# Relation rows gathered by DMA for one tile in four, a softmax in pairs of heads, another order of loads, and a bias fill in place of a table copy

**Profile.** The page is one execution under the profiler, slowest core; times in us unless marked ns, Lnnn a source line. Parts: engine busy times, 40 slices in busy tenths (PEclk is TensorE's granted clock), DMA queues, the critical chain, the costliest instruction groups (busy, mean ns, idle before and its releaser), DMA issues. The chain is left out here.

```text
span 2507.8 us, 49421 instructions
## 1 busy us (share of the span) xinstructions
PE 2070.9 (83%) x14363; PEld 1691.6 (67%) x14363; DVE 1929.8 (77%) x7755; ACT 1330.2 (53%) x3166; POOL 1229.8 (49%) x1416
## 2 busy tenths in 40 slices
PE   3777777689997777669997079992899999999998
PEld 2555555489996777647775079992677777777776
DVE  4999999978885777779987957672877777777774
ACT  1899999923332454568885000000465666656565
POOL 2764444167746776277760037775433333333332
PEclk9999999989998899879998579996899999999999
DMA  3888888666748999655551045662333333333321
GB/s 90 263 256 242 243 243 245 189 203 198 200 148 246 300 299 294 212 155 163 161 162 34 8 127 179 204 211 95 122 102 108 108 103 112 102 113 103 107 100 51
DMA packets 354022, 413.95 MB, mean 165 GB/s; under 512 B 51578, under 2 KB 235278, under 8 KB 353754
## 3 DMA queue, kind: packets, MB, share of 16 engines
q1 hardware_dynamic: 316186, 340.50, 42.7%
q0 software_dynamic: 34496, 69.37, 11.0%
q10 hardware_dynamic: 3072, 0.92, 0.2%
HBM read 264.11 MB, written 179.90 MB: 177 GB/s over the span
## 5 line engine op out<-in xcount | busy, mean ns | idle before, releaser
L1746 PEld LDWEIGHTS p_y<-w,g_T 128*128 128x128 f32 x3136 | 365.4, 192 | 46.4 <-issue 24.2
L1746 PE MATMUL p_y<-w,g_T 128*128 128x128 f32 x3136 | 365.8, 275 | 0.0
L1764 ACT ACTIVATE nT<-p_n 128x512 f32<-128x512 f32 x98 | 58.6, 598 | 563.0 <-PE p_n L1754 563.0
L1739 PE MATMUL p_f<-nT,w 128*128 128x512 f32 x784 | 355.2, 596 | 0.0
L1729 POOL TENSOR_TENSOR rstd<-var,minus_half 128x4 f32<-128x4 f32 x98 | 113.5, 1158 | 450.1 <-ACT res L1777 449.9
L548 POOL DMA_INDIRECT x_dst<-in_x_dram,idx x196 | 191.7, 978 | 227.2 <-DMA edge_x<-x_dst 145.3
L1771 ACT ACTIVATE g_T<-p_f,bf 128x512 f32<-128x512 f32 x392 | 266.8, 681 | 32.2 <-PE p_f L1739 32.1
L902 POOL DMA_INDIRECT h_src<-h_table,idx x196 | 191.6, 978 | 100.5 <-issue 56.7
L1131 POOL DMA_INDIRECT x_src<-x_rows,idx x196 | 185.3, 946 | 109.2 <-issue 53.7
L1739 PEld LDWEIGHTS p_f<-nT,w 128*128 128x128 f32 x784 | 142.3, 192 | 142.2 <-issue 142.2
L1550 POOL DMA_INDIRECT x_rows<-xv,idx x196 | 196.9, 1004 | 78.6 <-issue 56.6
(11 more groups left out here) (309 smaller groups left out, 5613.0 us busy)
## 6 DMA issues: line engine op xcount, KB each, us to landing
xs<-x_rows SPq DMA_DIRECT2D x98, 512.0 KB, 3.6
x_in<-in_x_dram SPq DMA_DIRECT2D x98, 256.0 KB, 3.9
h_table<-h_rows SPq DMA_DIRECT2D x98, 256.0 KB
x_rows<-x_in SPq DMA_DIRECT2D x98, 256.0 KB, 2.8
out_dram<-res SPq DMA_DIRECT2D x98, 256.0 KB, 2.2
x_rows<-x_rows SPq DMA_DIRECT2D x50, 500.0 KB
edge_x<-x_dst SPq DMA_DIRECT2D x98, 128.0 KB, 3.1
h_own<-edge_x SPq DMA_DIRECT2D x49, 256.0 KB, 4.7
```

Of the source, the lines that this page charges most:

```text
L1739: e.matmul(p_f[ch][:], w_1[:, ch * P:(ch + 1) * P], nT[:, g % 2, :], start=True, stop=True).then_inc(f_prod, 1)
L1746: mm = e.matmul(p_y[g % 2][:, a * D:(a + 1) * D], g_T[:, g % 2, ch, a * P:(a + 1) * P], w_2[:, ch, :], start=(ch == 0), stop=(ch == FCH - 1))
```

**Starting point.**

| | before |
|---|---|
| median of 3 runs | 2508.52 us |
| the profiled execution, its own time | 2509.51 us |
| its span | 2507.8 us |
| PE busy | 2070.9 us (83%) |
| DVE busy | 1929.8 us (77%) |
| ACT busy | 1330.2 us (53%) |
| POOL busy | 1229.8 us (49%) |
| DMA | 413.95 MB, mean 165 GB/s |

**Task.**

```python
def _layer(h, e_h, src, dst, iso_mask, norm, W_r, W_sl, W_el):
    self_msg = jnp.where(iso_mask[:, None], h @ W_el, h @ W_sl)
    msg = (e_h + h[src]) @ W_r
    agg = jax.ops.segment_sum(msg, dst, num_segments=h.shape[0])
    return rrelu(agg * norm + self_msg)
...
h = _layer_norm(x, g1, b1)
q, k, v = h @ Wq + bq, h @ Wk + bk, h @ Wv + bv       # 8 heads of 16
e = jnp.sum(q[d_all] * k[s_all], axis=-1) / np.sqrt(HD)   # the edges and one loop per node
m = segment_max(e, d_all); p = jnp.exp(e - m[d_all]); alpha = p / segment_sum(p, d_all)[d_all]
agg = segment_sum(alpha[:, :, None] * v[s_all], d_all)
agg = jnp.where(deg[:, None, None] > 0, agg, 0)
x = x + agg @ Wo + bo
x = x + gelu(_layer_norm(x, g2, b2) @ W1 + bf1) @ W2 + bf2
...
x = _layernorm(x + L0(x))     # L0: _layer twice, e_h = rel_embed[edge_type]
x = _layernorm(x + L1(x))     # L1: the attention and the feed-forward part above
```

**Patch.**

- Layer 0: the first tile of each group takes its relation rows from an indirect gather of the relation table (49 gathers, issued during dense), and its source rows into a buffer of their own; TensorE makes one-hot products for three tiles instead of four. Of the first 16 groups (before: 6), the source rows of the other tiles are gathered during dense. The one-hot comparison and the message sum are each split in two instructions.
- Layer 1: the half of the table that held a copy of x1 is filled with the output bias, from SBUF; weighted writes the attention rows plus bias there, with ScalarE; ffn adds the two halves.
- Softmax: the logits are turned in four pairs of heads; scans of 512 elements read PSUM, a second scan backwards gives the maximum or the sum of a whole segment; segments over several rows are joined by a scan over [8, 196]; the division is made in weighted, in the layout of that stage, in seven batches.
- Prepare: source and type numbers are loaded on ScalarE's queue, ahead of weights and vectors; the vectors come as rows and are turned by TensorE.

```diff
-    EARLY = 6
+    EARLY = 16
+    assert GE + EARLY * (GT - 1) <= NG
...
-                    for t, a in ((dst_i, dst), (src_i, src), (type_i, edge_type_200)):
-                        e.dma_start(t[0:FULL, :], a[0:FULL * W].rearrange("(q i) -> q i", i=W)).then_inc(edges_in, 16)
-                        e.dma_start(t[FULL:Q, 0:REST], a[FULL * W:E].rearrange("(q i) -> q i", i=REST)).then_inc(edges_in, 16)
+                    e.dma_start(dst_i[0:FULL, :], dst[0:FULL * W].rearrange("(q i) -> q i", i=W)).then_inc(edges_in, 16)
+                    e.dma_start(dst_i[FULL:Q, 0:REST], dst[FULL * W:E].rearrange("(q i) -> q i", i=REST)).then_inc(edges_in, 16)
...
+                    e.wait_ge(filled, 8)
+                    for t, a in ((src_i, src), (type_i, edge_type_200)):
+                        e.dma_start(t[0:FULL, :], a[0:FULL * W].rearrange("(q i) -> q i", i=W)).then_inc(edges_in, 16)
+                        e.dma_start(t[FULL:Q, 0:REST], a[FULL * W:E].rearrange("(q i) -> q i", i=REST)).then_inc(edges_in, 16)
+                    e.wait_ge(edges_in, 10 * 16)
+                    for n, a in enumerate((L1_gnn_g1, L1_gnn_b1, L1_gnn_g2, L1_gnn_b2, L1_gnn_bv, L1_gnn_bq, L1_gnn_bk)):
+                        e.dma_start(vec_rows[n:n + 1, :], a.rearrange("(a p) -> a p", a=1)).then_inc(vec_rows_in, 16)
+                    e.dma_start(vec_rows[7:VECS, :], L1_gnn_bf1.rearrange("(c p) -> c p", p=P)).then_inc(vec_rows_in, 16)
                     for n, a in enumerate((L1_gnn_Wv, L1_gnn_Wq, L1_gnn_Wk)):
                         e.dma_start(w_vqk[:, n * D:(n + 1) * D], a).then_inc(loaded, 16)
-                    for n, a in enumerate((L1_gnn_g1, L1_gnn_b1, L1_gnn_g2, L1_gnn_b2)):
-                        e.dma_start(gcol[:, n:n + 1], a.rearrange("(p a) -> p a", a=1)).then_inc(loaded, 16)
                     e.dma_start(bf2_rows[:], L1_gnn_bf2.partition_broadcast(P)).then_inc(loaded, 16)
-                    for n, a in enumerate((L1_gnn_bv, L1_gnn_bq, L1_gnn_bk)):
-                        e.dma_start(vecs[:, n:n + 1], a.rearrange("(p a) -> p a", a=1)).then_inc(loaded, 16)
                     e.dma_start(bo_rows[:], L1_gnn_bo.partition_broadcast(P)).then_inc(loaded, 16)
...
+                    e.wait_ge(vec_rows_in, 8 * 16)
+                    e.transpose(p_att[:, 2 * P:2 * P + VECS], vec_rows[:], ident[0:VECS, 0:VECS]).then_inc(vec_turned, 1)
+                    e.wait_ge(vec_cols_ready, 1)
+                    e.wait_ge(loaded, 8 * 16)
...
-                        if m < EARLY * GT:
-                            e.indirect_dma_start(out=x_src[:, m, :], out_offset=None, in_=x,
-                                                 in_offset=bass.IndirectOffsetOnAxis(ap=idx[:, SRC, m:m + 1], axis=0))\
+                        if m < GE:
+                            t = m * GT
+                            e.indirect_dma_start(out=e_h[:, t, :], out_offset=None, in_=L0_gnn_rel_embed,
+                                                 in_offset=bass.IndirectOffsetOnAxis(ap=idx[:, TYPE_ID, t:t + 1], axis=0))\
+                                .then_inc(early_in, 16)
+                        elif m - GE < EARLY * (GT - 1):
+                            t = (m - GE) // (GT - 1) * GT + 1 + (m - GE) % (GT - 1)
+                            e.indirect_dma_start(out=e_h[:, t, :], out_offset=None, in_=x,
...
-                            e.dma_start(both_table[n * RUN:(n + 1) * RUN, X2, :], both_table[n * RUN:(n + 1) * RUN, X1, :]).then_inc(copied, 16)
+                            e.dma_start(both_table[n * RUN:(n + 1) * RUN, ATT, :].rearrange("(p a) d -> p a d", a=RUN_ROWS),
+                                        bo_rows[0:RUN // RUN_ROWS, :].unsqueeze(1).to_broadcast([RUN // RUN_ROWS, RUN_ROWS, D])).then_inc(filled, 16)
...
-                        for g in range(EARLY, GE):
-                            k = g - EARLY
-                            if k >= AHEAD:
-                                e.wait_ge(msg_ready, g - AHEAD + 1)
-                            for t in range(g * GT, (g + 1) * GT):
+                        for g in range(GE):
+                            wait(e, msg_ready, g - AHEAD + 1)
+                            t = g * GT
+                            e.indirect_dma_start(out=x_first[:, g % AHEAD, :], out_offset=None, in_=x,
+                                                 in_offset=bass.IndirectOffsetOnAxis(ap=idx[:, SRC, t:t + 1], axis=0))\
+                                .then_inc(gathered[g % AHEAD], 16)
...
+                            if g < EARLY:
+                                continue
+                            for t in range(g * GT + 1, (g + 1) * GT):
...
-                            for j in range(GT):
+                            for j in range(GT - 1):
...
-                                ins = e.tensor_scalar(onehot[:, g % 2, half, :].rearrange("p (q i) -> p q i", q=2),
-                                                      rows[:, g % RN, :, 0:W], rel_id[:, half:half + 1], None, ALU.is_equal)
...
+                                e.tensor_scalar(onehot[:, g % 2, half, 0:P], row_of(g, 1, TYPE), rel_id[:, half:half + 1], None, ALU.is_equal)
+                                ins = e.tensor_scalar(onehot[:, g % 2, half, P:GROUP - P], rows[:, g % RN, 1, 0:W],
+                                                      rel_id[:, half:half + 1], None, ALU.is_equal)
...
+                            e.tensor_tensor(msg[:, g % 2, 0, :], x_first[:, g % AHEAD, :], e_h[:, g * GT, :], ALU.add)
+                            e.tensor_tensor(msg[:, g % 2, 1:GT, :].rearrange("p j d -> p (j d)"), p_rel[g % 2][:, 0:GROUP - P],
+                                            e_h[:, g * GT + 1:(g + 1) * GT, :].rearrange("p j d -> p (j d)"), ALU.add).then_inc(msg_ready, 1)
...
-                    chain(e.tensor_tensor(both[:], self_logit, edge_logit, ALU.max))
-                    e.tensor_tensor_scan(flat(top[:]), flat(gap_prev[:]), flat(both[:]), -LOW, ALU.add, ALU.max)
-                    chain(e.tensor_tensor_scan(flat(top_next[:])[:, ::-1], flat(gap_next[:])[:, ::-1], flat(both[:])[:, ::-1], -LOW,
-                                               ALU.add, ALU.max))
-                    e.tensor_copy(sides[:, 0, :], top_next[:, :, 0])
-                    e.tensor_copy(sides[:, 1, :], top[:, :, W - 1]).then_inc(sides_ready, 1)
...
-                    chain(e.reciprocal(flat(top[:]), flat(top[:])))
-                    e.tensor_tensor(weight, weight, top[:], ALU.mult).then_inc(alpha_ready, 1)
-                    chain(e.tensor_tensor(top[:], top[:], over_heads(done_t), ALU.mult))
-                    e.tensor_tensor(self_weight, self_weight, top[:], ALU.mult).then_inc(alpha_ready, 1)
...
+                    def largest_to_here(n):
+                        e.wait_ge(both_turned, n + 1)
+                        e.tensor_tensor_scan(flat(run[:, n, :, :]), flat(gap_prev[:]), bank(TURN_BOTH, n)[0:Q, :], -LOW,
+                                             ALU.add, ALU.max).then_inc(ran, 1)
+
+                    def largest(n):
+                        e.wait_ge(ran, n + 1)
+                        e.tensor_tensor_scan(flat(top[:, pair(n), :])[:, ::-1], flat(gap_next[:])[:, ::-1],
+                                             flat(run[:, n, :, :])[:, ::-1], -LOW, ALU.add, ALU.max).then_inc(top_ready, 1)
+
+                    def gaps(n):
+                        e.wait_ge(top_turned, n + 1)
+                        for first in (HEADS, 0):
+                            row = turned_rows(logits, first + 2 * n)
+                            e.tensor_tensor(row, row, bank_columns(TURN_TOP, n), ALU.subtract).then_inc(gap_ready, 1)
+
+                    def sum_to_here(n):
+                        e.wait_ge(weight_turned, n + 1)
+                        e.wait_ge(top_ready, n + 1)
+                        e.tensor_tensor_scan(flat(run[:, n, :, :]), flat(keep_prev[:]), bank(TURN_WEIGHT, n)[0:Q, :], 0.0,
+                                             ALU.mult, ALU.add).then_inc(ran, 1)
+
+                    def sum_of_all(n):
+                        e.wait_ge(ran, PAIRS + n + 1)
+                        e.tensor_tensor_scan(flat(total[:, pair(n), :])[:, ::-1], flat(keep_next[:])[:, ::-1],
+                                             flat(run[:, n, :, :])[:, ::-1], 0.0, ALU.mult, ALU.max).then_inc(total_ready, 1)
+
+                    def add_others(n, s):
+                        for h in (2 * n, 2 * n + 1):
+                            e.scalar_tensor_tensor(out=total[:, h, :], in0=(in_first, in_last)[s][:], scalar=other_sum[:, s, h:h + 1],
+                                                   in1=total[:, h, :], op0=ALU.mult, op1=ALU.add).then_inc(fixed, 1)
...
+                    largest_to_here(0)
+                    e.wait_ge(link_ready, 2)
+                    e.tensor_scalar(link[:], link[:], -1.0, LOW, ALU.add, ALU.mult).then_inc(link_ready, 1)
+                    largest_to_here(1)
+                    largest(0)
```

(135 more changed lines are left out.)

307 lines of the change are left out of this document (173 added, 134 removed).

**After the run.** Slower: a run takes 1.4% more time than it did.

The changed kernel takes 2543.72 us (median of 8 runs, 2538.77 to 2553.18) against 2508.35 us for the kernel before on the same chip. The ratio is 1.0144 with a 95% interval of 1.0127 to 1.016: slower by 35 us.

The account below looks back on a forecast made before the run. The prediction took the bound to differ by stage, such as DVE's chain in softmax, TensorE in layer 0 and Pool's gathers in layer 1. Sum: 2508.5 - 52 - 18 + 3 - 10 - 8 = 2423 us, between 2400 and 2448.

Parts of the forecast that it names:

- layer 1 shortens by 8 us: Layer 1: the copy's reads go, Pool's 196 gathers (248 us in a row) stay; only Pool's few waits and the tail shorten.
- The strongest way to the other side: Layer 1: bias fill writes from SBUF slower than the copy, backs up the queue, some 90 us longer; 2520 us; slower 0.02.
- Softmax: Softmax, up to weighted's first product: DVE's chain of 105 us becomes about 53 us with scans of 512 elements; minus 52 us.
- Layer 0: Layer 0, bound by TensorE: 196 fewer instructions are 22 us, but DVE comes near the new period; minus 18 us.
- Dense: Dense: its 73 additional gathers fit Pool's idle time; 3 us charged for their DMA traffic.
- Prepare: Prepare: edge numbers arrive about 10 us sooner with two queues and no single-element vectors ahead; minus 10 us.
- Weighted: Weighted: keeps its 196 scatters, so no change.

**Why the prediction was wrong.**

Forecast were 2423 us, between 2400 and 2448, and faster with a chance of 0.96; measured were 2543.7 us, 1.4% slower than before.

**The step that failed: layer 1 shortens by 8 us, because Pool's gathers stay and only reads are taken away.** It lengthened by 124.8 us, from 302.2 to 427.0 us, and this is the main cause of the outcome. The forecast treated the fill as the copy with its reads taken away. But the fill has another shape, 125 by 8 rows instead of 1000 rows, and with it only 5 DMA engines instead of 10 carry its 500 KB in each of 50 steps. Shown by runs: with the fill cut into 128 by 8 rows, which 16 divides, the same kernel took 2393.4 us, 150 us less than with 125 by 8; and the kernel before, whose copy alone was rewritten as 125 by 8, took 2619.5 us instead of 2508.9 us. The traces show it too: fewer than 5 DMA packets were under way at once in under 1% of the time in both kernels with 125 by 8, but 5 or 6 in 21%; with 1000 rows it was fewer than 10 in under 1%.

**The size follows from the engine with the most bytes.** A step moves some 1152 KB beside the fill or copy (loads of 128 KB, 256 KB and 256 KB, a store of 256 KB, gathers of 256 KB), 72 KB per engine, and 500 KB with it. With 5 engines the fullest has 100 + 72 = 172 KB in 8.06 us, or 7.77 us for the rewritten copy; with 10 it has 50 + 72 = 122 KB in 5.52 us before, and 5.63 us in the changed kernel with the old copy put back. That is 21 to 22 KB per us in all four. With 16 engines it has 104 KB, 4.7 us by the same rate, which is less than the 5.15 us that Pool needs for four gathers: then Pool's pace holds, and the stage took 274 us. These bytes per engine are an estimate from the sizes of the DMAs and the number of engines; no view gives them. The number of engines is the rule of the Trainium skill (DMA: Bandwidth & Descriptors, "Why a DMA increments its semaphore by 16 and not by 1"), and the runs agree with it.

**How it reached the compute engines.** Fill, loads and stores are issued on one queue, and the issue behind the fill sat for about 6 us. Finished rows left their buffers late (DVE waited 148.7 us for stores, before 44.0), so the next products came late, and Pool waited 133.2 us for TensorE to free its buffers. The forecast's premise, that Pool's gathers bound this stage, was not true even at 10 engines: a step took 5.52 us (5.78 us from the 13th to the 48th) and Pool's four gathers 5.15 us, Pool had waited only 11.0 us for TensorE, and the DMA engines were at 0.98 busy between 765 and 1040 us. The stage ran on for 42.2 us after Pool's last gather; with the fill over 16 engines only 21.3 us were left of that, and layer 1 took 274 us, 28 us less than before and not 8. The share of 0.98 was the warning, and the forecast has no term for it.

**The strongest way to the other side was named, with about the right size but another cause.** The forecast had the fill back up the queue and make layer 1 about 90 us longer, for 2520 us. It put that down to slow writes out of SBUF. Reading SBUF is not what cost the time: with five engines each, the fill from 125 partitions cost 120 us over the old copy and the DRAM copy 111 us, and with 16 engines the fill from 128 partitions was 31 us faster than the DRAM copy with 10 (2393.4 against 2424.0 us). That its size came near the truth is luck. Given how near to full the DMA was, a chance of 0.02 for this was far too small.

**A second cost, which is not what made this change slow.** A fill that reads few partitions is slow also with enough engines: 16 engines reading 16 partitions took 2499.6 us where 128 partitions took 2393.4 us, and 10 engines took 2657.5 us from 10 partitions and 2446.7 us from 50. The packets took 49 ns and 53 ns with 16 and 10 partitions, against 41 to 43 ns elsewhere; why is not shown.

**Softmax: minus 52 us forecast, minus 57.4 us measured** (105.5 to 48.1 us, up to the first product of the next stage). Right in mechanism: the scans of 512 elements took 1.20 us each, where 1.1 had been estimated, and the long reciprocal of 12.95 us became seven of 1.54 us, of which one stands before the first product.

**Layer 0: minus 18 us forecast, minus 21.5 us measured.** Right: TensorE's instructions were the bound, at 0.111 us each with the clock at its full level of 2.4 GHz, and four fewer per group, 196 in all, came out in full. DVE rose to 78.1 of 80 us and just did not take over.

**Dense: plus 3 us forecast, plus 1.7 us measured**, for 73 more gathers.

**Prepare: minus 10 us forecast, minus 2.3 us measured.** The loads were expected to finish 10 us sooner on two queues, but DVE began at 20.92 us instead of 23.68 us. All ten loads had been issued by 13.1 us (before: by 19.5 us), so the order of issue no longer held them up. What did can be read from the row of the window from 4 to 17 us of the changed kernel:

```profile
4.00:17.00 13.00, 0.00 (x0) 0.00 (x0) 0.00 (x0) 0.00 (x0) 0.16 (x1) 1.00 0.07 22
```

A share of 0.07 of 16 engines is one engine, at 22 GB/s, with both queues in use. The destination, source and type numbers and the shifted destination numbers are loaded as 97 rows each, some 340 KB together, and no number up to 16 but 1 divides 97. At 22 KB per us that is an estimated 15 to 16 us, whatever queue issues them. So the cause is by this row the same as in layer 1; loads cut otherwise were not tried.

**Weighted: no change forecast, minus 7.3 us measured.** ScalarE took a pass over from DVE and the loads of x1 are issued two steps later; which of them gave it was not tried.

Without layer 1 the forecast was minus 77 us and the traces show minus 90 us; with the old copy put back the kernel took 2424.0 us, where 2423 had been forecast for the whole change. That this agrees to 1 us is luck: more gained in softmax, layer 0 and weighted made up for less in prepare and for a layer 1 that took 306.9 us and not 294. With the fill over 16 engines the kernel took 2393.4 us, which lies outside the forecast's range on the other side.

**What to carry to other kernels.**

Before a DMA is reshaped, factor its outer sizes: 1000 rows as 125 by 8 ran on 5 engines, and 1024 rows as 128 by 8 on 16, which was worth 150 us here, six per cent of the kernel. The same look at the 97-row loads of prepare would have shown why a second queue gained 2 us and not 10. Count a DMA-heavy stage by the bytes of its fullest engine, not by the mean share, which fell from 0.98 to 0.68 while the stage became 40% longer. And where one queue issues everything, look at the issue that stands behind the big DMA: it took 6 us instead of 3, in a step that grew from 5.5 to 8.1 us.

**What the runs showed of the hardware that was not expected.**

- Reading the same 512-byte rows out of SBUF again and again costs little when they are spread over many partitions (with five engines 8.06 us per step from 125 partitions, and 7.77 us for a copy from DRAM; 4.90 us from 128 partitions on 16 engines), but much when they lie in few: 7.18 us per step for 16 partitions on 16 engines, 10.30 us for 10 partitions on 10 engines.
- Loads of 97 rows on two queues at once ran at the rate of one engine: a share of 0.07 of 16, and 22 GB/s from 4 to 17 us.
- With 16 engines the fill let the DMA run at a share of 1.02 and 318 GB/s between 742 and 1000 us, where the kernel before had 0.98 and 295 GB/s from 765 to 1040 us. TensorE's mean granted clock in these windows was 0.97 and 0.93 of the full 2.4 GHz; with 5 engines, from 765 to 1040 us, it was 0.84. TensorE was busy in 0.81, 0.77 and 0.64 of the three windows.
- A one-hot comparison of 512 elements took 505 ns; for three quarters of them, split into 128 and 256, DVE took 300 and 355 ns, 655 ns together: two instructions for three quarters of the elements cost 150 ns more than one for all.
